# A last pass in a step of its own with doubled PSUM banks, and the mixer's products in the bank of q

**Profiler page.** How to read it: one execution, slowest core, us unless ns; L and a number is a source line. 1 busy time by engine, 2 the same in 40 slices (tenths; PEclk the granted TensorE clock), 3 DMA queues, 4 the chain that set the end, 5 groups by cost and what they waited for, 6 DMA issues and landing times. The chain is left out here.

```text
span 5182.5 us, 147348 instructions
## 1 busy us (share of the span) xinstructions
PE 4860.1 (94%) x38766; PEld 4492.2 (87%) x38766; DVE 4027.2 (78%) x13465; ACT 3900.3 (75%) x10328; POOL 3791.5 (73%) x5133
## 2 busy tenths in 40 slices
PE   7899999999999999999999999999856999999996
PEld 6799988989898989989898989899745999999996
DVE  7899999989898999989999999999744444444442
ACT  5688888888888888888888888888743666666664
POOL 6687887878787888778787877888641766666764
PEclk9999999999999999999999999999998999999998
DMA  2355554545454545545454545555445498888987
GB/s 59 97 149 143 143 145 140 145 139 148 140 148 139 143 142 146 144 139 147 138 147 139 148 140 141 145 145 147 129 133 225 132 246 221 241 240 240 251 229 163
DMA packets 1692444, 821.30 MB, mean 158 GB/s; under 512 B 1095328, under 2 KB 1623584, under 8 KB 1689936
## 3 DMA queue, kind: packets, MB, share of 16 engines
q1 hardware_dynamic: 1690528, 816.80, 56.0%
q10 hardware_dynamic: 1584, 0.79, 0.1%
HBM read 413.17 MB, written 270.01 MB: 132 GB/s over the span
## 5 line engine op out<-in xcount | busy, mean ns | idle before, releaser
L482 POOL TENSOR_TENSOR x_t<-x_t,y 128x512 f32<-128x512 f32 x512 | 769.5, 1528 | 433.6 <-ACT y L416 433.6
L416 ACT ACTIVATE y<-bank,zbias 128x128 f32<-128x128 f32 x2112 | 776.9, 368 | 396.0 <-PE bank L382 263.9
L438 DVE TENSOR_TENSOR th_t<-x_t,bank 128x512 f32<-128x512 f32 x528 | 528.7, 1042 | 653.4 <-PE bank L353 571.3
L382 PE MATMUL bank<-y,VT 128*128 128x128 f32 x4216 | 868.8, 288 | 11.5 <-issue 10.9
L360 PE MATMUL bank<-th_t,WzT 128*128 128x128 f32 x4224 | 807.4, 277 | 18.3 <-DVE th_t L438 13.9
L642 PEld LDWEIGHTS bank<-WqT,xh 128*128 128x128 f32 x4096 | 538.7, 192 | 245.3 <-issue 245.3
L746 ACT ACTIVATE onT<-bank,orstd 128x128 f32<-128x128 f32 x2048 | 585.5, 369 | 199.4 <-POOL orstd L819 197.8
L382 PEld LDWEIGHTS bank<-y,VT 128*128 128x128 f32 x4216 | 671.5, 189 | 64.5 <-issue 18.5
L728 ACT ACTIVATE thT<-bank,srstd 128x128 f32<-128x128 f32 x2048 | 584.9, 370 | 175.9 <-POOL srstd L800 175.8
L360 PEld LDWEIGHTS bank<-th_t,WzT 128*128 128x128 f32 x4224 | 636.5, 193 | 21.7 <-DVE th_t L438 21.6
L800 POOL TENSOR_TENSOR srstd<-veps,minus_half 128x4 f32<-128x4 f32 x512 | 531.3, 1038 | 89.8 <-POOL veps L795 89.6
(11 more groups left out here) (130 smaller groups left out, 11190.2 us busy)
## 6 DMA issues: line engine op xcount, KB each, us to landing
xin<-in_x SPq DMA_DIRECT2D x512, 256.0 KB, 2.9
qin<-q_image SPq DMA_DIRECT2D x512, 256.0 KB, 2.7
x2in<-in_x SPq DMA_DIRECT2D x512, 256.0 KB, 2.9
x_scratch<-x1o SPq DMA_DIRECT2D x1024, 128.0 KB, 2.0
out<-x_t SPq DMA_DIRECT2D x256, 512.0 KB, 6.6
r_t<-r_scratch SPq DMA_DIRECT2D x51, 32.0 KB, 2.1
r_scratch<-rS ACTq DMA_DIRECT2D x3, 256.0 KB, 22.4
r_scratch<-rS SPq DMA_DIRECT2D x3, 256.0 KB, 21.8
```

The costliest lines, as they stand in the source:

```text
L382: pe.matmul(z_b[c][g % 2][:, u * CC:(u + 1) * CC], VT[:], last, start=False, stop=(u == GS - 1), skip_group_check=True).then_inc(pre_ps[c], 1)
L416: act.activation(y[c][:, g % RING, u, :], z_b[c][g % 2][:, u * CC:(u + 1) * CC], ACT.Sigmoid, bias=zbias[:]).then_inc(y_sb[c], 1)
L482: pool.tensor_tensor(dst, dst, y[c][:, g % RING, :, :].rearrange("p u (x q) -> p q x u", x=XP), ALU.add).then_inc(slot_free[c], 1)
```

**Timings so far.**

- median of 3 runs: 5178.06 us (5173.8 to 5178.4)
- the profiled execution: 5184.33 us
- its span, first to last instruction: 5182.5 us
- TensorE busy over the span: 94%
- VectorE, ScalarE, GpSimd busy: 78%, 75%, 73%
- granted TensorE clock, mean: 0.989

**Task.**

```
x  = x + norm_c( mixer( ln_c(x) ) ) * g            # normalised over the channels
t  = tokens(x)
t  = t + ffn( ln_t(t) )

mixer:  q, k, v = three 128x128 products per token, 4 heads of 32
        q = softmax(q within a head) * 32**-0.5
        k = softmax(k over all 16384 tokens of the image);  v = v / n
        context = k^T v  (per head, over the image);  out = context^T q;  out = w_out out + b_out
ffn:    Wx = batchnorm(W t) over all tokens of all images
        y[t] = sigmoid(Wx[t] + V y[t-1])           # a scan along the tokens
```

**Modification.** D becomes 7, so the second pass lags one step more. The mixer's products move from the bank of xT to the bank of q, behind the step's last transposes; their readers move to the next step (ACT's GT behind the copy of xh, DVE's ctxT and MT behind the first statistics), and TensorE's waits for the readers move from the step's first transposes to the q products. The last image's second pass leaves `step` (the argument `last` ends the second pass there at image B - 1) and gets steps of its own, `tail`, on TensorE, ScalarE, GpSimd and VectorE, in which o alternates between banks 4 and 2 (`k_b`, free by then) and x1T between 5 and 3 (`q_b`). Lags within `tail` are one larger where a bank was added: "on" comes two steps behind o, x1T three, thT and gram five. SyncE's steps keep their code.

```diff
-D = 6
+D = 7
...
+        o_t, x1T_t = [o_b, k_b], [x1T_b, q_b]
...
+            image(B - 1, FIRST)
+            for s in range(D):
+                step(Step(B, s, None, B - 1))
+            for s in range(HEAD):
+                if s < 5:
+                    step(Step(B, D + s, None, B - 1))
+                tail(Tail(s))
+            with eng.Fori(0, (NC - HEAD) // 4) as k:
+                for s in range(HEAD, HEAD + 4):
+                    tail(Tail(s, k))
+            for s in range(NC, NC + 6):
+                tail(Tail(s))
...
                     if S.has(3):
                         pe.wait_ge(q_sub, S.upto(3))
+                    if S.at(4):
+                        pe.wait_ge(gT_sb, S.b)
+                    if S.at(5):
+                        pe.wait_ge(ctx_sb, S.b)
+                    if S.at(6):
+                        pe.wait_ge(m_sb, S.b)
                     for t in range(TL):
                         i = pe.matmul(q_b[:, tile(t)], xh[:, S.slot(2, 2), tile(t)], WqT[:], start=True, stop=True)
...
+                if S.at(3) or S.at(4) or S.at(5):
+                    if S.has(2):
+                        pe.wait_ge(q_sub, S.upto(2))
+                    if S.s == 3:
+                        pe.wait_ge(gs_sb, S.b)
+                        pe.transpose(q_b[:, 0:C], Gs[:], ident[:]).then_inc(gT_ps, 1)
...
+            def tail(S):
+                if S.has(0):
+                    pe.wait_ge(q_in[S.slot(0, 4)], 16 * S.in_slot(0, 4))
...
+                    else:
+                        pe.wait_ge(o_nrm, S.upto(2))
+                    for t in range(TL):
+                        i = pe.matmul(o_t[S.slot(0, 2)][:, tile(t)], qin[:, S.slot(0, 4), tile(t)], MT[:], start=True, stop=True)
+                    i.then_inc(o_ps, 1)
...
+                if S.at(4):
+                    act.wait_ge(gT_ps, S.b)
+                    act.copy(GT[:], q_b[:, 0:C]).then_inc(gT_sb, 1)
...
+                if S.at(5):
+                    dve.wait_ge(ctx_ps, S.b)
+                    dve.tensor_tensor(ctxT[:], q_b[:, 0:C], head_mask[:], ALU.mult).then_inc(ctx_sb, 1)
+                if S.at(6):
+                    dve.wait_ge(m_ps, S.b)
+                    if S.has(A2 + D - 1):
+                        dve.wait_ge(o_ps, S.b * NC - NC)
+                    dve.tensor_tensor(MT[:], q_b[:, 0:C], bias_rows[:], ALU.add).then_inc(m_sb, 1)
```

More of the change, by code:

```diff
@@ L219, in build, with __init__ @@
         class Step:
[L222 to L223 removed]
+            def __init__(self, b, s, k=None, last=B):
+                self.b, self.s, self.k, self.last = b, s, k, last
             def has(self, lag):
@@ L251, in build, with __init__, has, images @@
         TAIL = D + 5
[L253 to L263, removed]
-            with eng.Fori(2, B - 1) as b:
[L265 to L268, removed]
+        class Tail(Step):
+            def __init__(self, s, k=None):
+                super().__init__(B - 1, s, k)
+            def has(self, lag):
+                if self.k is not None:
+                    assert lag <= self.s < self.s + NC - HEAD
+                return 0 <= self.s - lag < NC
+        def images(eng, step, tail):
+            def image(b, first):
+                for s in range(first):
+                    step(Step(b, s, None, B - 1))
+                with eng.Fori(0, (NC - first) // 4) as k:
+                    for s in range(first, first + 4):
+                        step(Step(b, s, k, B - 1))
+            image(0, FIRST)
+            image(1, FIRST)
+            with eng.Fori(2, B - 1) as b:
+                image(b, HEAD)
+            image(B - 1, FIRST)
[10 more added lines that the diff above has]
+                tail(Tail(s))
         def store_r(eng, half):
@@ L667, in step @@
                     i.then_inc(gram_ps, 1)
[L668 to L679, removed]
                 if S.has(1):
@@ L691, in _ @@
+            images(pe, step, tail)
             pe.wait_ge(bn_c, 1)
@@ L765, in step, with tail @@
                     act.activation(alpha[:, a4:a4 + 1], nmax[:, 1 - p:2 - p], ACT.Exp, bias=nmax[:, p:p + 1], scale=-1.0).then_inc(al_sb, 1)
[L766 to L770, removed]
+            def tail(S):
+                if S.has(5):
+                    p = S.slot(5, 2)
+                    act.wait_ge(s_rstd, S.upto(5))
+                    act.wait_ge(gram_ps, S.upto(7))
+                    for t in range(TL):
+                        i = act.activation(thT[:, p, t, 0:C], x1T_t[p][:, t * C:(t + 1) * C], ACT.Copy, scale=srstd[:, p, t:t + 1])
+                    i.then_inc(thT_sb, 1)
+                if S.has(0):
+                    p = S.slot(0, 2)
+                    act.wait_ge(o_ps, S.upto(0))
+                    act.wait_ge(o_sum, S.upto(2))
+                    act.activation(sq[:, p, :], o_t[p][:], ACT.Square).then_inc(o_sq, 1)
+                if S.has(1):
+                    p = S.slot(1, 2)
+                    act.wait_ge(o_rstd, S.upto(1))
+                    act.wait_ge(on_ps, S.upto(3))
+                    for t in range(TL):
+                        i = act.activation(onT[:, p, t * C:(t + 1) * C], o_t[p][:, t * C:(t + 1) * C], ACT.Copy,
+                                           scale=orstd[:, p, t:t + 1])
+                    i.then_inc(o_nrm, 1)
+            images(act, step, tail)
             store_r(act, 1)
```

105 lines of the change are left out of this document (87 added, 18 removed).

**Predicted.** TensorE with its weight loads bounds both passes side by side; a serial path of 5.85 us a step paces the last second pass. Gains 48 + 2 + 81 = 131 us off 5178.06 give 5047 us, range 5026 to 5078.

**After the run.**

| | before | after |
|---|---|---|
| median | 5178.23 us (4 runs, 5173.8 to 5179.57) | **5049.65 us** (4 runs, 5043.63 to 5052.16) |
| profiled execution, its span | 5184.33, 5182.5 us | 5051.68, 5049.9 us |

A forecast was written before the change was run, and what follows sets the result against it.

The forecast's parts named there:

- Part 1 and 2: Both passes side by side: mixer transposes stop waiting, 48 us (bounds 38 to 59); D = 7 frees 2 us.
- rival B: Mixer's gain does not arrive, TensorE waiting for VectorE or GpSimd elsewhere; costs 35 to 45 us, about 5085; chance 0.08.
- The ring of 3.06: Last second pass, ScalarE's order: o, square 1.17, scaling of chunk before 0.60, next o 1.29; 3.06 us a step.
- the 3.15 a step: Last second pass: 3.06 us plus twice the loops' 0.05; 29 steps take 91.4 us; step bounds 2.75 and 5.85.
- five resources stand close to the ring: Last second pass: ScalarE 2.74, VectorE 2.61, GpSimd 2.58, weight loads 2.7, DMA 2.75 us a step, within 0.5 of 3.06.
- The rule on short transfers: Stores to x_scratch in runs under 512 B: DMA engines would pace the last pass, 5054 or 5072 us; chance 0.14.
- one full latency to the third o (5.85): Start of the last second pass: from o of the first chunk to o of the third, 5.85 us.
- The drain: Last second pass, last o to the last gram's end: 16 us instead of 20.6, bounds 13 and 20.6.
- Nothing in it changes: Scan, the third stage: left as it was, gain 0 us.
- the start: From the image before's last o to o of the last image's third chunk: 14.7 us, a gain of 2.8.
- Rival C: Last second pass: something keeps o in step with its own scaling, gain only in the drain; 5132 us; chance 0.02.
- Rival D: ScalarE's copy into `q_image` waits for a later `qin` load; slower, 5287 us at 0.5 us a step; chance 0.02.

The follow-up runs named there:

- Experiment 5: Changed kernel with ScalarE's scaling of the chunk before put ahead of the new chunk's square in the last second pass: 5081.84 us, ratio 0.9813.
- experiments 3 and 4: Changed kernel, last pass from chunk 4: loads on 64 of 128 partitions, 5044.85 us; or one more unread 256 KB load per step, 5060.26 us.
- Experiment 8: Changed kernel with each shared tail step put ahead of the image before's step, and the two banks swapped: 5051.51 us, ratio 0.9759.
- experiment 9: Changed kernel with the x1T of the image before's last chunk put in the bank of xT: 5043.29 us, ratio 0.974.
- experiments 10 to 12: Steps written out ahead of the last image's loop: kernel before, 8 for 16, 5171.89 us; changed kernel, 16 for 8, all four engines 5072.52, all but TensorE 5050.07.
- experiment 11: Changed kernel with 16 instead of 8 steps of the last second pass written out ahead of its loop: 5072.52 us, ratio 0.9799.
- experiment 6: Changed kernel with one bank for o, two for x1T, and ScalarE's scaling ahead of the square: 5166.0 us, ratio 0.9977.
- experiment 7: Changed kernel with one bank for x1T and two for o: 5163.27 us, ratio 0.9969.

**Why the prediction was right, and where not.**

- **Part 1 and 2** (48 + 2): right. 51.3 us were measured at the end of the first passes; in the image shown steps 3 to 5 became 3.39 us shorter, where 3.3 was worked out. VectorE and GpSimd did not take over (rival B): an image became shorter by 3.17 us. Image 1, the first with a second pass beside it, became 5.24 us shorter (218.51 to 213.27 from its first L602 or L616 to the next image's), 2.0 more than the others: that is part 2, one chunk less there.
- **The ring of 3.06 and the 3.15 a step**: right, 91.32 us for 29 steps against 91.4, but the numbers agree in part by luck. The first of the 29 steps took 5.38 us and the others 3.07 on average. And the ring's terms were set too long: 0.60 is the whole duration of the square, where the scaling starts 0.48 us behind the square's start, and 1.29 to the next o was 1.19 to 1.22. The ring alone would be 2.86, and GpSimd's factors make up the step, in line with the prediction's remark that five resources stand close to the ring. Experiment 5 shows that the order on ScalarE sets the step, experiments 3 and 4 that the DMA engines do not.
- **The rule on short transfers**: the Trainium skill's statement (page "DMA: Bandwidth & Descriptors", section "Specifications") that a transfer reaches line rate only from 512 B up does not decide here. With the 256-byte stores in it the queue reached shares of 0.92 and 1.04, and half the loads left the step as it was. No run changed the length of the stores.
- **"one full latency to the third o (5.85)"** is the step that failed: it took 13.01 us. The prediction gave every chunk of the last image its two banks and forgot that the image before, in the same steps, still has one x1T bank, and that TensorE takes the two in turn. Experiment 8 shows that the order of the two is not the cause, experiment 9 that the bank is (4.8 of the 7.2 us that it took too long). For the rest the rows point at GpSimd's order, which was not tested.
- **The drain** of 16: right, 15.82.
- **"Nothing in it changes"**, of the scan: wrong by 7.5 us, through the place of TensorE's code (experiments 10 to 12). It made up for the start by chance; without it the time would have been near 5057, still in the range.
- **Rival C** (the banks do not overlap): did not occur. **Rival D**: ScalarE shows no wait before its copy into `q_image`.

**What to carry to other kernels.**

When a stretch in which no engine is full gets a second buffer, look for the rings that are left through the order of work on each engine, and price the one that takes longest a step, with the distances from start to start; and give the second buffer to the neighbour that runs in the same steps as well. In an order of work laid out for two second banks, one of them was worth nothing here without the other. Code written out ahead of a loop may move that loop's time: compare a stage that the change does not touch before the gain is put down to the change.

**What was not expected of the hardware.**

- TensorE stood for up to 2.1 us on "issue" at the jump of a long loop, and in three kernels up to 2.55 us a second time a few instructions later, depending on what code of TensorE lies ahead of the loop. With the lower granted clock behind it (0.57 to 0.79 over 8 us in experiment 11) that moved the scan between 1217 and 1241 us.
- With one second bank alone, TensorE's longest idle piece in a step was some 3 us before o (experiment 6) and 2.4 us before x1T (experiment 7), and the granted clock was 0.73 and 0.75 on average, between its two levels of 1.2 and 2.4 GHz. In the last pass of the kernel before the longest was 1.6 us, and the clock 1.00. The passes with one second bank then took longer per step than the serial one at full clock.
- One queue of DMAs reached 294 GB/s with loads of 256 KB and stores in 256-byte runs mixed.
